# The experts' second product in fp32 instead of three bf16 products of high and low parts

## The chip, the cores and the metric

The kernel runs on all 8 cores of one Trainium2 chip, each core with two of the 16 samples and no exchange between them. The metric is the device time in microseconds of the slowest core; the value given is the median of several executions.

## The reference

The reference is a chain of four layers on x of 16 x 128 x 128 (fp32): a rotation by two angles, a small adapter with a layer norm, an attention block with 16 heads of width 8 and a feed-forward of width 512, and a mixture of 8 experts of which each token takes two. Only the last one is touched:

```
h_flat = h.reshape(-1, D)                                   # D = 128
probs = softmax(h_flat @ router_w); gates, idx = top_k(probs, 2)
gates = gates / gates.sum(-1, keepdims=True)
combine = zeros((N, E)).at[arange(N)[:, None], idx].add(gates)
hid  = relu(einsum('nd,edf->nef', h_flat, exp_w1) + exp_b1)  # 8 experts, f = 512
eout = einsum('nef,efd->ned', hid, exp_w2) + exp_b2
y = einsum('ned,ne->nd', eout, combine)
return x + y
```

## The kernel before, in words

Each core has two samples (NB = 2) of 128 tokens, so every activation is a tile of 128 partitions. The program is written by engine: in each block, functions are defined and then called in an order written out by hand, and semaphores connect them. SyncE loads everything at the start; each expert's two weight matrices come as one transfer, and the second sample's attention bias comes between experts 3 and 4. GpSimd issues no DMA; it takes inverse roots and subtractions.

The attention runs as eight steps of four heads each. For each, TensorE multiplies queries by keys in fp32 (`scores`, L688), VectorE adds the bias and takes minima of the negated scores (`maxima`, L1078, two calls per step), ScalarE takes exponentials (`exps`, L437), TensorE turns them (`transposes`, L701), ScalarE copies to bf16 (`turned_high`, L443), VectorE subtracts (`turned_low`, L1086) and TensorE multiplies by the values (`context`, L715 to L717). Then, per sample, come `context_normed` (L1096), the output product, the feed-forward (`ff_up` L750, `ff_down` L757, both fp32) and the style norm.

The experts run as 16 units n, unit n being expert n % 8 of sample n // 8. For a unit TensorE runs `expert_up(n)`: four groups of 128 hidden columns, each three bf16 products (L791 to L793) of the high and low parts of weights and input. `hidden(n)` takes it out of one of three PSUM banks, with bias: on ScalarE for even n (L489, four instructions with Relu), on VectorE for odd n (L1205, one instruction over 512 columns, without the Relu). ScalarE's `hidden_high(n)` (L498) makes the bf16 high part, with the Relu for odd n. `hidden_low(n)` subtracts: on GpSimd for even n (L329), on VectorE for odd n (L1215). `expert_down(n)` (L808 to L810) is four chunks of three bf16 products into one of two banks, and VectorE's `gated_sum(n)` (L1225) adds it to the result with its gate. The hidden tiles have four slots.

The second matrix of each expert is split too: VectorE makes the high part (`weights2_high`, L1190, eight calls strewn between maxima and later steps), and the low part is made on GpSimd for experts 0 and 2 (L321) and on VectorE for the other six (`weights2_low`, L1196). The first matrix is split by ScalarE (L416) and GpSimd (L315); this stays. A down block before waits for w2_low, for hide_low and for the gated sum two units earlier. The up blocks run one to four units ahead of the down blocks; the order of TensorE's queue is at the end of its block, and the change does not alter the order of what stays. The second sample enters the experts through `style_in(1)`, `style_stats(1)`, `mixture_in(1)` and `mixture_low(1)`, which stand in the queues between the units.

Of the kernel before, what the change touches and what calls it, by code (L numbers as in the profile page):

```python
# [13 lines left out]
ALU = mybir.AluOpType  # L14
# [20 lines left out]
FF = 512  # L35
# [46 lines left out]
def build(nc, xT, bias, mask, idx, vecs, mats, smls, experts, out):  # L82
    with ExitStack() as ctx:
# [150 lines left out]
        s_w2_high, s_w2_low_pool, s_w2_low_dve = sem("s_w2_high"), sem("s_w2_low_pool"), sem("s_w2_low_dve")  # L234
        s_eu, s_hid_act, s_hid_dve = sem("s_eu"), sem("s_hid_act"), sem("s_hid_dve")
        s_high, s_low_pool, s_low_dve = sem("s_high"), sem("s_low_pool"), sem("s_low_dve")
# [15 lines left out]

        def wait_low(engine, n):

            engine.wait_ge(s_low_pool if on_act(n) else s_low_dve, count(n))

        def low_on_dve(e):

            return e % 2 == 1 or e >= E // 2
# [26 lines left out]
        def _(pool):  # L286
# [30 lines left out]
            def weights2_low(e):  # L317
                if low_on_dve(e):
                    return
                pool.wait_ge(s_w2_high, e + 1)  # L320
                pool.tensor_tensor(w2_low[:, e, :], w_sb[:, e, FF:], w2_high[:, e, :], ALU.subtract).then_inc(s_w2_low_pool, 1)  # L321

            def hidden_low(n):

                slot = n % SLOTS
                pool.wait_ge(s_high, n + 1)
                if n >= SLOTS:
                    pool.wait_ge(s_ed, n - SLOTS + 1)
                pool.tensor_tensor(hide_low[:, slot, :], hide[:, slot, :], hide_high[:, slot, :], ALU.subtract).then_inc(s_low_pool, 1)  # L329

# [15 lines left out]
            weights2_low(0)  # L346
            weights2_low(2)
# [11 lines left out]
            hidden_low(0)  # L359
            inverse_root(3, 1)  # L360
            hidden_low(2)
            inverse_root(4, 1)
            hidden_low(4)
            hidden_low(6)
            hidden_low(8)
            hidden_low(10)
            hidden_low(12)
            hidden_low(14)

        @block.scalar  # L370
        def _(act):
# [109 lines left out]
            def hidden(n):  # L481
# [3 lines left out]
                if n >= SLOTS:  # L485
                    wait_low(act, n - SLOTS)
# [4 lines left out]

            def hidden_high(n):

                slot = n % SLOTS
                act.wait_ge(s_hid_act if on_act(n) else s_hid_dve, count(n))
                if n >= SLOTS:
                    act.wait_ge(s_ed, n - SLOTS + 1)
                act.activation(hide_high[:, slot, :], hide[:, slot, :], ACT.Copy if on_act(n) else ACT.Relu).then_inc(s_high, 1)  # L498
# [53 lines left out]
            hidden_high(0)  # L552
            hidden_high(1)
            hidden(2)
            gates_turned(0)
            hidden_high(2)
            hidden_high(3)
            hidden(4)
            style_in(1)
            hidden_high(4)  # L560
            hidden_high(5)
            hidden(6)
            mixture_high(1)
            hidden_high(6)
            hidden_high(7)
            route_exp(1)
            hidden(8)
            hidden_high(8)
            hidden_high(9)
            hidden(10)  # L570
            hidden_high(10)
            hidden(12)
            hidden_high(11)
            hidden_high(12)
            hidden_high(13)
            hidden(14)
            gates_turned(1)
            hidden_high(14)
            hidden_high(15)

        @block.tensor
        def _(pe):
# [323 lines left out]
        def _(dve):  # L906
# [281 lines left out]
            def weights2_high(e):  # L1188
                dve.wait_ge(s_w[e], 16)
                dve.tensor_copy(w2_high[:, e, :], w_sb[:, e, FF:]).then_inc(s_w2_high, 1)  # L1190

            def weights2_low(e):
                if not low_on_dve(e):
                    return
                dve.wait_ge(s_w2_high, e + 1)
                dve.tensor_tensor(w2_low[:, e, :], w_sb[:, e, FF:], w2_high[:, e, :], ALU.subtract).then_inc(s_w2_low_dve, 1)  # L1196

            def hidden(n):
# [280 lines left out]
```

## Time and profile before

| | |
|---|---|
| median of 3 runs | 89.76 us (89.49 to 89.95) |
| profiled execution: span of the slowest core (core 2) | 86.7 us |
| profiled execution: its own device time | not given apart from its span; the median lies 3.1 us above the span |
| spans of the 8 cores | 85.6 to 86.7 us |
| TensorE busy | 69.3 us (80%), 654 products |
| VectorE busy | 66.8 us (77%), 247 instructions |
| ScalarE busy | 55.5 us (64%), 142 instructions |
| GpSimd busy | 31.3 us (36%), 44 instructions |
| DMA | 8.78 MB, nearly all in the first 31 us |

The profile is one execution, on its slowest core. Products of TensorE are pipelined, so a record is longer than the distance to the next start; the distance is what a queue of them costs. The granted clock is given as a share of 2.4 GHz. L numbers are lines of the kernel.

### The profile page before, as it was taken

To read this page: it belongs to the slowest core of one execution; us is meant where nothing else is said; L and a number is where in the kernel's file an instruction comes from. 1 tells how busy PE (TensorE), PEld (TensorE's weight loads), DVE (VectorE), ACT (ScalarE), POOL (GpSimd) and SP (SyncE) were. 2 spreads that over 40 slices of the span, in tenths; PEclk is the share of its full clock that TensorE was granted. 3 is DMA by queue.
4 is the path that set the end of the run, shared out by engine and by line. 5 is a ranking of instruction groups with operands and counts; after the bars stand their busy time and mean duration, and the time that the engine had idled before them with its cause. 6 is when DMAs were issued, how large, how long until landed. Compare 5 with 4: busy or idle time off the path is not lost.

```text
span 86.7 us, 1958 instructions; the slowest of 8 cores (85.6 to 86.7 us)
## 1 busy us (share of the span) xinstructions
PE 69.3 (80%) x654; PEld 54.9 (63%) x654; DVE 66.8 (77%) x247; ACT 55.5 (64%) x142; POOL 31.3 (36%) x44
## 2 busy tenths in 40 slices
PE   0008999699996499959889956899999899959990
PEld 0008778473373085638769615899989789949870
DVE  3775338765999699998786774765989999999960
ACT  6007851867559999976733952588699469868600
POOL 7020033339957003700952083004515705514500
PEclk9999999999999999995555597556999999999999
DMA  0889999999999810000000000000000000000001
GB/s 1 134 217 326 298 321 350 293 378 316 334 351 333 272 28 0 0 4 0 0 8 0 0 0 0 0 0 0 8 0 0 0 0 8 27 4 8 0 4 30
DMA packets 2905, 8.78 MB, mean 101 GB/s; under 512 B 592, under 2 KB 976, under 8 KB 2640
## 3 DMA queue, kind: packets, MB, share of 16 engines
q1 hardware_dynamic: 2896, 8.67, 32.4%
q8 instruction: 5, 0.08, 0.5%
q14 instruction: 4, 0.03, 0.1%
HBM read 8.54 MB, written 0.13 MB: 100 GB/s over the span
## 4 chain that ended last, share of the span: by engine, by line
PE 54%; DVE 17%; ACT 9%; issue 7%; DMA 5%; POOL 3%; SPq 1%; DVEq 0%
DMA sml_sb<-in_smls 5%; PE bank L791 5%; PE bank L808 5%; PE bank L793 4%; PE bank L792 4%; ACT probs L437 4%; PE bank L688 4%; PE bank L810 4%; PE bank L809 4%; DVE negs L1078 3%; PE bank L757 3%; POOL rstd L298 3%; PE bank L701 3%; PE bank L750 2%; ACT pT_high L443 2%
## 5 line engine op out<-in xcount | busy, mean ns | idle before, releaser
L329 POOL TENSOR_TENSOR hide_low<-hide,hide_high 128x512 bf16<-128x512 f32 x8 | 9.3, 1167 | 13.1 <-ACT hide_high L498 9.7
L791 PE MATMUL bank<-hT_high,w_high 128*128 128x128 bf16 x64 | 13.0, 237 | 0.0
L792 PE MATMUL bank<-hT_low,w_high 128*128 128x128 bf16 x64 | 13.0, 237 | 0.0
L793 PE MATMUL bank<-hT_high,w_low 128*128 128x128 bf16 x64 | 13.0, 237 | 0.0
L298 POOL TENSOR_TENSOR rstd<-var,neghalf 128x1 f32<-128x1 f32 x10 | 5.8, 583 | 19.1 <-DVE var L1024 19.1
L808 PE MATMUL bank<-w_high,hide_high 128*128 128x128 bf16 x64 | 11.5, 219 | 1.4 <-issue 1.2
L498 ACT ACTIVATE hide_high<-hide 128x512 bf16<-128x512 f32 x16 | 9.9, 626 | 3.8 <-DVE hide L1205 3.1
L437 ACT ACTIVATE probs<-negs,negmax 128x128 f32<-128x128 f32 x32 | 10.2, 391 | 2.5 <-DVE negmax L1078 2.5
L810 PE MATMUL bank<-w_high,hide_low 128*128 128x128 bf16 x64 | 11.5, 219 | 0.0
L809 PE MATMUL bank<-w_low,hide_high 128*128 128x128 bf16 x64 | 11.5, 219 | 0.0
L315 POOL TENSOR_TENSOR w_low<-w_sb,w_high 128x512 bf16<-128x512 f32 x8 | 9.0, 1158 | 6.0 <-ACT w_high L416 6.0
L688 PE MATMUL bank<-k_bd,q_g 128*128 128x512 f32 x16 | 9.7, 688 | 0.8 <-DVE k_bd L1061 0.8
L489 ACT ACTIVATE hide<-bank,vec_sb 128x128 f32<-128x128 f32 x32 | 9.1, 367 | 0.9 <-PE bank L793 0.9
L808 PEld LDWEIGHTS bank<-w_high,hide_high 128*128 128x128 bf16 x64 | 6.2, 97 | 2.3 <-issue 2.0
L1078 DVE CUSTOM_DVE_ANT_0 negs<-bank,bias_sb 128x128 f32<-128x128 f32 x32 | 7.2, 280 | 0.0
L791 PEld LDWEIGHTS bank<-hT_high,w_high 128*128 128x128 bf16 x64 | 6.8, 107 | 0.4 <-DVE hT_low L1158 0.2
L793 PEld LDWEIGHTS bank<-hT_high,w_low 128*128 128x128 bf16 x64 | 6.9, 108 | 0.0
L792 PEld LDWEIGHTS bank<-hT_low,w_high 128*128 128x128 bf16 x64 | 6.9, 107 | 0.0
L1086 DVE TENSOR_TENSOR pT_low<-bank,pT_high 128x512 bf16<-128x512 f32 x8 | 5.3, 685 | 1.6 <-ACT pT_high L443 1.6
L701 PE MATMUL bank<-mat_sb,probs 128*128 128x128 f32 x32 | 5.4, 315 | 1.3 <-DVE pT_low L1086 1.3
L416 ACT ACTIVATE w_high<-w_sb 128x512 bf16<-128x512 f32 x8 | 4.9, 625 | 2.3 <-DMA w_sb<-in_experts 2.2
L1215 DVE SCALAR_TENSOR_TENSOR hide_low<-hide,hide_high 128x512 bf16<-128x512 f32 x8 | 6.3, 793 | 0.0
(195 smaller groups left out, 184.6 us busy)
## 6 DMA issues: line engine op xcount, KB each, us to landing
w_sb<-in_experts SPq DMA_DIRECT2D x8, 512.0 KB, 15.0
bias_sb<-in_bias SPq DMA_DIRECT2D x2, 1024.0 KB, 12.3
mat_sb<-in_mats SPq DMA_DIRECT2D x1, 640.0 KB, 6.9
mat_sb<-in_mats SPq DMA_DIRECT2D x1, 580.0 KB, 20.3
mat_sb<-in_mats SPq DMA_DIRECT2D x1, 256.0 KB, 4.4
x_sb<-in_xT SPq DMA_DIRECT2D x1, 256.0 KB, 5.1
sml_sb<-in_smls SPq DMA_DIRECT2D x1, 192.0 KB, 19.9
sml_sb<-in_smls SPq DMA_DIRECT2D x1, 168.0 KB, 4.6
```

The costliest lines, as they stand in the source:

```text
L329: pool.tensor_tensor(hide_low[:, slot, :], hide[:, slot, :], hide_high[:, slot, :], ALU.subtract).then_inc(s_low_pool, 1)
L437: ins = act.activation(probs[:, b, h, :], negs[:, g, j, :], ACT.Exp, scale=-1.0, bias=negmax[:, b, h:h + 1])
L489: ins = act.activation(hide[:, slot, col], P[n % UP_BANKS][:, col], ACT.Relu, bias=vec("exp_b1", e * FC + c, 1))
L498: act.activation(hide_high[:, slot, :], hide[:, slot, :], ACT.Copy if on_act(n) else ACT.Relu).then_inc(s_high, 1)
L688: pe.matmul(score_bank(s)[:, :], q_g[:, b, g, :], k_bd[:, b, :, :].rearrange("p j k -> p (j k)"), start=False, stop=True).then_inc(s_score, 1)
L791: pe.matmul(bank[:, col], w1_high[:, e, col], hT_high[:, b, :], start=True, stop=False)
L792: pe.matmul(bank[:, col], w1_high[:, e, col], hT_low[:, b, :], start=False, stop=False)
L793: ins = pe.matmul(bank[:, col], w1_low[:, e, col], hT_high[:, b, :], start=False, stop=True)
L808: pe.matmul(down_bank(n), hide_high[:, slot, tok], w2_high[:, e, col], start=(c == 0), stop=False)
L809: pe.matmul(down_bank(n), hide_high[:, slot, tok], w2_low[:, e, col], start=False, stop=False)
L810: ins = pe.matmul(down_bank(n), hide_low[:, slot, tok], w2_high[:, e, col], start=False, stop=(c == FC - 1))
L1078: ins = dve.tensor_tensor_reduce(negs[:, g, j, :], score_bank(s)[:, j * S:(j + 1) * S], bias_sb[:, b, h, :], -1.0, 3e38, ALU.add, ALU.min, ...
```

## The change

The second product reads `hide` and the second half of `w_sb` as they are, in fp32: four products per unit. The bf16 copies of the second weights and of the hidden tile, the functions that make them and their semaphores go. VectorE's `hidden` now takes the Relu itself, in four instructions. `hidden(n)` on both engines waits for down block n - 4, as the slot is now read by TensorE itself. A down block waits for the expert's transfer, for `hidden(n)` and for the gated sum two units earlier. In the diff below, the first part declares the tiles, the second is ScalarE's, the third TensorE's and the last VectorE's; left out are the removed functions of GpSimd (`weights2_low`, two calls, and `hidden_low`, eight) and of VectorE (`weights2_high`, eight calls, `weights2_low`, six, `hidden_low`, eight), and the removed calls of `hidden_high` (16).

```diff
-        w1_high, w1_low, w2_high, w2_low = [sb(n, [128, E, FF], BF16) for n in ("w1_high", "w1_low", "w2_high", "w2_low")]
+        w1_high, w1_low = [sb(n, [128, E, FF], BF16) for n in ("w1_high", "w1_low")]
         SLOTS = 4
         hide = sb("hide", [128, SLOTS, FF])
-        hide_high, hide_low = sb("hide_high", [128, SLOTS, FF], BF16), sb("hide_low", [128, SLOTS, FF], BF16)
...
             def hidden(n):
                 e, slot = n % E, n % SLOTS
                 act.wait_ge(s_eu, n + 1)
                 if n >= SLOTS:
-                    wait_low(act, n - SLOTS)
+                    act.wait_ge(s_ed, n - SLOTS + 1)
...
-            def hidden_high(n):
-                slot = n % SLOTS
-                act.wait_ge(s_hid_act if on_act(n) else s_hid_dve, count(n))
-                if n >= SLOTS:
-                    act.wait_ge(s_ed, n - SLOTS + 1)
-                act.activation(hide_high[:, slot, :], hide[:, slot, :], ACT.Copy if on_act(n) else ACT.Relu).then_inc(s_high, 1)
...
             def expert_down(n):
                 e, slot = n % E, n % SLOTS
-                pe.wait_ge(s_w2_low_dve if low_on_dve(e) else s_w2_low_pool,
-                           sum(1 for other in range(e + 1) if low_on_dve(other) == low_on_dve(e)))
-                wait_low(pe, n)
+                pe.wait_ge(s_w[e], 16)
+                wait_out_of_bank(pe, n)
                 if n < 2:
                     pe.wait_ge(s_pt_low, STEPS - 1 + n)
                 else:
                     pe.wait_ge(s_sum, n - 2 + 1)
                 for c in range(FC):
-                    col, tok = slice(c * D, (c + 1) * D), slice(c * S, (c + 1) * S)
-                    pe.matmul(down_bank(n), hide_high[:, slot, tok], w2_high[:, e, col], start=(c == 0), stop=False)
-                    pe.matmul(down_bank(n), hide_high[:, slot, tok], w2_low[:, e, col], start=False, stop=False)
-                    ins = pe.matmul(down_bank(n), hide_low[:, slot, tok], w2_high[:, e, col], start=False, stop=(c == FC - 1))
+                    tok = slice(c * S, (c + 1) * S)
+                    ins = pe.matmul(down_bank(n), hide[:, slot, tok], w_sb[:, e, FF + c * D:FF + (c + 1) * D], start=(c == 0),
+                                    stop=(c == FC - 1))
                 ins.then_inc(s_ed, 1)
...
             def hidden(n):
                 e, slot = n % E, n % SLOTS
                 dve.wait_ge(s_eu, n + 1)
                 if n >= SLOTS:
-                    dve.wait_ge(s_high, n - SLOTS + 1)
-                    wait_low(dve, n - SLOTS)
-                dve.tensor_tensor(hide[:, slot, :].rearrange("p (c s) -> p c s", c=FC),
-                                  P[n % UP_BANKS][:, :].rearrange("p (c s) -> p c s", c=FC),
-                                  vec("exp_b1", e * FC, FC).unsqueeze(2).to_broadcast([128, FC, S]), ALU.add).then_inc(s_hid_dve, 1)
+                    dve.wait_ge(s_ed, n - SLOTS + 1)
+                for c in range(FC):
+                    col = slice(c * S, (c + 1) * S)
+                    ins = dve.tensor_scalar(hide[:, slot, col], P[n % UP_BANKS][:, col], vec("exp_b1", e * FC + c, 1), 0.0,
+                                            ALU.add, ALU.max)
+                ins.then_inc(s_hid_dve, 1)
```

## Rows read from the trace of the kernel before

**Rows 1.** The page: span, busy time by engine, granted clock in 40 slices.

```profile
span 86.7 us, 1958 instructions; the slowest of 8 cores (85.6 to 86.7 us)
PE 69.3 (80%) x654; PEld 54.9 (63%) x654; DVE 66.8 (77%) x247; ACT 55.5 (64%) x142; POOL 31.3 (36%) x44
...
PEclk9999999999999999995555597556999999999999
```

**Rows 2.** Busy time by stretch: us, PE, PEld, DVE, ACT, POOL busy, PEclk, DMA.

```profile
55.05:60.39 5.34, 5.34 (x46) 5.31 (x46) 3.61 (x12) 3.80 (x12) 1.16 (x1) 0.55 0.00 0
60.39:84.21 23.82, 22.23 (x358) 20.61 (x355) 22.26 (x53) 16.52 (x43) 9.23 (x9) 1.00 0.02 5
22.10:37.80 15.70, 12.65 (x99) 7.54 (x97) 14.71 (x81) 14.11 (x43) 6.76 (x6) 1.00 0.52 176
```

**Rows 3.** The chain that ended last, 22 to 24 us: start, us, what.

```profile
22.39 0.20 DVE negs L1078
...
23.33 0.65 issue
23.98 0.12 DVE w_high L1190
```

**Rows 4.** ScalarE in order of time, first exponentials: start, us, instruction, idle before.

```profile
24.84 2.45 ACT L437 ACTIVATE probs<-negs,negmax 128x128 f32<-128x128 f32 x8 [0.93 <-DVE negmax L1078]
```

**Rows 5.** The chain that ended last, 35 to 38 us.

```profile
35.34 0.69 DVE w_high L1190
...
36.48 0.24 DVE rsum L1096
...
37.86 0.67 PE bank L743 x2
```

**Rows 6.** Line 1190, the casts of the second weights: ns min, median, max.

```profile
L1190 DVE CAST w_high<-w_sb x8: 411/416/1304, 22.9 to 46.9; 128x512 bf16<-128x512 f32 x8
```

**Rows 7.** TensorE on core 0 in order of time; then line 757 on core 2.

```profile
58.34 0.22 PE L792 MATMUL bank<-hT_low,w_high 128*128 128x128 bf16 x1
58.39 0.22 PE L793 MATMUL bank<-hT_high,w_low 128*128 128x128 bf16 x1
58.45 1.11 PE L757 MATMUL bank<-mat_sb,ff 128*128 128x128 f32 x8
...
L757 PE MATMUL bank<-mat_sb,ff x16: 275/421/582, 47.0 to 60.2; 128*128 128x128 f32 x16
```

**Rows 8.** TensorE in order of time, around four waits in the expert stage.

```profile
63.59 0.28 PE L763 MATMUL bank<-mat_sb,nrm 128*128 128x128 f32 x1
64.05 0.22 PE L808 MATMUL bank<-w_high,hide_high 128*128 128x128 bf16 x1 [0.17 <-issue]
...
67.46 0.22 PE L810 MATMUL bank<-w_high,hide_low 128*128 128x128 bf16 x1
67.90 0.39 PE L767 MATMUL bank<-mat_sb,hT 128*128 128x8 f32 x2 [0.23 <-DVE hT L1152]
...
69.71 0.22 PE L793 MATMUL bank<-hT_high,w_low 128*128 128x128 bf16 x1
70.04 0.22 PE L808 MATMUL bank<-w_high,hide_high 128*128 128x128 bf16 x1
...
76.01 0.22 PE L793 MATMUL bank<-hT_high,w_low 128*128 128x128 bf16 x1
77.28 0.22 PE L808 MATMUL bank<-w_high,hide_high 128*128 128x128 bf16 x1 [1.05 <-issue]
```

**Rows 9.** Costliest groups of the page: ScalarE's high parts and VectorE's low parts.

```profile
L498 ACT ACTIVATE hide_high<-hide 128x512 bf16<-128x512 f32 x16 | 9.9, 626 | 3.8 <-DVE hide L1205 3.1
...
L1215 DVE SCALAR_TENSOR_TENSOR hide_low<-hide,hide_high 128x512 bf16<-128x512 f32 x8 | 6.3, 793 | 0.0
```

**Rows 10.** Line 1011, a tensor_scalar from PSUM: ns min, median, max.

```profile
L1011 DVE TENSOR_SCALAR x2T<-bank,ada x2: 410/410/411, 16.4 to 21.4; 128x128 f32<-128x128 f32 x2
```

**Rows 11.** VectorE groups by form, 22 to 40 us: busy, mean ns.

```profile
L1190 DVE CAST w_high<-w_sb 128x512 bf16<-128x512 f32 x6 | 4.0, 679 | 0.0
...
L1196 DVE TENSOR_TENSOR w_low<-w_sb,w_high 128x512 bf16<-128x512 f32 x2 | 1.4, 676 | 0.0
```

More of the change, by code:

```diff
@@ L251, in wait_out_of_bank @@
             engine.wait_ge(s_hid_act if on_act(n) else s_hid_dve, count(n))
[L253 to L259, printed above, removed]
         block = ctx.enter_context(nc.Block())
@@ L315, in weights_low @@
                 pool.tensor_tensor(w1_low[:, e, :], w_sb[:, e, 0:FF], w1_high[:, e, :], ALU.subtract).then_inc(s_w_low, 1)
[L317 to L323, printed above, removed]
-                slot = n % SLOTS
-                pool.wait_ge(s_high, n + 1)
-                if n >= SLOTS:
-                    pool.wait_ge(s_ed, n - SLOTS + 1)
-                pool.tensor_tensor(hide_low[:, slot, :], hide[:, slot, :], hide_high[:, slot, :], ALU.subtract).then_inc(s_low_pool, 1)
             def residual_b2(b):
@@ L358, in _ @@
             inverse_root(4, 0)
-            hidden_low(0)
             inverse_root(3, 1)
-            hidden_low(2)
             inverse_root(4, 1)
[L363 to L368, printed above, removed]
         @block.scalar
@@ L1186, in gate_shares @@
                 dve.tensor_scalar(gates[:, b, :], weight[:, b, :], share[:, b:b + 1], None, ALU.mult).then_inc(s_gates, 1)
[L1188 to L1196, printed above, removed]
             def hidden(n):
@@ L1202, in hidden @@
                 if n >= SLOTS:
-                    dve.wait_ge(s_high, n - SLOTS + 1)
-                    wait_low(dve, n - SLOTS)
-                dve.tensor_tensor(hide[:, slot, :].rearrange("p (c s) -> p c s", c=FC),
-                                  P[n % UP_BANKS][:, :].rearrange("p (c s) -> p c s", c=FC),
-                                  vec("exp_b1", e * FC, FC).unsqueeze(2).to_broadcast([128, FC, S]), ALU.add).then_inc(s_hid_dve, 1)
-            def hidden_low(n):
-                slot = n % SLOTS
-                dve.wait_ge(s_high, n + 1)
-                if n >= SLOTS:
-                    dve.wait_ge(s_ed, n - SLOTS + 1)
-                dve.scalar_tensor_tensor(hide_low[:, slot, :], hide[:, slot, :], 0.0, hide_high[:, slot, :], ALU.max, ALU.subtract
-                                         ).then_inc(s_low_dve, 1)
+                    dve.wait_ge(s_ed, n - SLOTS + 1)
+                for c in range(FC):
[3 more added lines that the diff above has]
+                ins.then_inc(s_hid_dve, 1)
             def gated_sum(n):
@@ L1263, in _ @@
             maxima(1, 0)
-            weights2_high(0)
-            weights2_high(1)
             maxima(0, 1)
@@ L1269, in _ @@
             maxima(1, 2)
-            weights2_high(2)
-            weights2_low(1)
             keys(1)
@@ L1280, in _ @@
             residual_in(1)
-            weights2_high(3)
             turned_low(2)
@@ L1287, in _ @@
             maxima(1, 6)
-            weights2_high(4)
             context_normed(0)
@@ L1292, in _ @@
             maxima(1, 7)
-            weights2_high(5)
             turned_low(4)
-            weights2_low(3)
             turned_low(5)
@@ L1305, in _ @@
             context_scaled(1)
-            weights2_low(4)
-            weights2_low(5)
-            weights2_high(6)
             ff_gated(0)
             attended(1)
-            weights2_high(7)
             ff_gated(1)
             attended_stats(1)
-            weights2_low(6)
             ff_residual(0)
@@ L1320, in _ @@
             deviation(3, 0)
-            weights2_low(7)
             attended_normed(1)
@@ L1341, in _ @@
             ff_normed(1)
-            hidden_low(1)
             hidden(5)
@@ L1348, in _ @@
             style_centred(1)
-            hidden_low(3)
             mixture_in(1)
@@ L1353, in _ @@
             mixture_low(1)
-            hidden_low(5)
             gated_sum(3)
@@ L1358, in _ @@
             gated_sum(4)
-            hidden_low(7)
             gated_sum(5)
@@ L1366, in _ @@
             hidden(11)
-            hidden_low(9)
             gated_sum(8)
             hidden(13)
-            hidden_low(11)
             gated_sum(9)
             gated_sum(10)
-            hidden_low(13)
             hidden(15)
@@ L1377, in _ @@
             gated_sum(12)
-            hidden_low(15)
             gated_sum(13)
```

22 lines of the change are left out of this document (removed).

## The prediction

> **What bounds the kernel now.** I read the page first. TensorE is busy 80% of an 86.7 us span and VectorE 77% [rows 1], so neither is the bound everywhere, and the span has to be read by stage. The clock row shows TensorE at full clock in the first half, near half from slice 19 to slice 28, and full again to the end [rows 1].
>
> The view by stretches gives three regimes [rows 2]. From 22.1 to 37.8 us (scores, maxima, exponentials) VectorE is busy 14.7 of 15.7 us and ScalarE 14.1; DMA still runs. From 55.05 us the experts start: 5.3 us in which TensorE is full at a mean clock of 0.55, then 23.8 us at clock 1.00 with TensorE busy 22.2 and VectorE 22.3. The casts and subtractions that the change removes lie in the first of these stretches and in the last. What lies between them (context, feed-forward) also holds six of the removed VectorE instructions, and there the chain of waits names other work.
>
> The chain of waits then says which removed instructions set the end. Near 23.3 us it has 0.65 us with nothing to show, a piece of a w2 cast, and no maximum [rows 3]. The ScalarE timeline shows the same from its side: the exponentials of the second group waited 0.93 us for VectorE [rows 4]. At 35.34 us it has 0.69 us of cast, and the reciprocal starts only at 36.48, which stands ahead of the last maxima and so of TensorE's next product at 37.86 [rows 5]. A cast normally takes 0.42 us, but up to 1.30 [rows 6]: that longest one runs beside a GpSimd subtraction of the first weights.
>
> **The change part by part.**
>
> *Attention stretch.* Gone are eight casts and six subtractions on VectorE, two subtractions on GpSimd. After the first four maxima (about 23.0) the second group's scores are ready, so without the two casts (23.0 to 24.3) its maxima start at once, and ScalarE's wait of 0.93 us [rows 4] goes. ScalarE then has work without a break through three groups of exponentials, the second sample's queries and two copies, all of which move ahead by it. The cast and subtraction at 26.0 delay the keys of sample 1; with them gone the keys are ready before the queries, so they take nothing back. I take 0.9 us. At 35.34 us the cast costs 1.14 us before the reciprocal [rows 5], but the reciprocal needs the last context product of sample 0, which TensorE finishes near 36.0 (an estimate: some 0.5 us of context products behind the scores); that product is late next, so only 0.5 of the 1.14 goes. Sum: -1.4 us. The casts and subtractions at 31.8, 38.6 and after 44 us run while VectorE would wait for ScalarE or TensorE: zero, and if that cover were gone they would be worth 0.4 to 0.7 us each. The floor of the term is the second gain alone, -0.5; its ceiling for the range is -2.0.
>
> The Trainium skill, SBUF — State Buffer, section "SBUF: two separate sides", says that VectorE and GpSimd share a port pair as an exclusive lock, so that one fully blocks the other. The 1.30 us against 0.42 us [rows 6] agrees.
>
> *Second product on TensorE.* Per unit twelve bf16 products become four fp32 ones, and the trace shows an fp32 product as two records. The nearest rows are exact in shape: the feed-forward's second product, fp32, 128x128 by 128 columns. On core 0 at full clock, its eight records fill 1.11 us behind the bf16 ones [rows 7]; a record at full clock lasts 0.28 at least, so seven spacings take 0.83, and with one more the block occupies 0.94 us (0.89 where fp32 stands ahead of it, as the spacing is 0.11 and only the first is longer). The bf16 records start each 0.055 us [rows 7], twelve in 0.67 us. Eleven of the 16 down blocks follow bf16 work, five follow fp32: 11 x 0.27 + 5 x 0.22 = +4.1 us, all in the stretch at full clock. Bounds: 16 x 0.22 = 3.5 and 16 x 0.27 = 4.3.
>
> The Trainium skill, FP8 and Floating Point Precision, section "TensorE Precision Notes", gives true fp32 four passes through the array. Against three bf16 products that is a third dearer, a rule that speaks against this change; by it alone the term is an estimate of 16 x 0.22 = 3.5 us. The spacing in the rows agrees.
>
> *Waits of TensorE that go.* In the stretch at full clock 29 blocks of 0.67 us are 19.4 of 23.8 us [rows 2]. Of the rest, four gaps are waits: 0.34 us before down block 1, 0.38 before the router, 0.27 before down block 5, 1.21 before down block 9 [rows 8] (from the last start shown and the spacing to the next start; 0.11 for the fp32 turn ahead of block 1). Down blocks 1, 5 and 9 wait for hidden_low, which is behind hide_high on ScalarE (0.63 us each) and 0.68 us and more on VectorE [rows 9]. All three go. The router's goes because TensorE arrives later: +0.2 us per down block. Sum -2.2 us.
>
> *What is added on VectorE.* hidden for odd units turns from one 512-column instruction into four of 128 columns with a scalar operand. A tensor_scalar from PSUM took 0.41 us alone [rows 10]; the maxima, queued, add 0.20 us each to the chain [rows 3]. Four are 0.85 to 1.6 us; I take 1.2 (queued, but with a scalar operand), against 0.6 now: +0.6 x 8 = 4.8 us busy. Gone on VectorE are eight hide_low, 6.3 us [rows 9], so VectorE is not loaded more. ScalarE loses sixteen copies, 9.9 us [rows 9], GpSimd its eight subtractions: neither is the bound, so zero by themselves. No DMA changes, and no queue is passed by a moved instruction.
>
> *The new wait.* hidden(n) now waits for down block n-4, since hide itself is read by TensorE. On VectorE, queued behind hidden(5) are the second sample's style statistics, and behind hidden(7) hT_low, for which up block 8 waits; both stand about 1 us later than their inputs. I count 0.3 us before up block 8. At the end hidden(15) waits for down block 11 and holds gated_sum(11), for which down block 13 waits: 0.2 us. Together +0.5, from 0 to 1.5; no row shows this wait, so the value is the slack left when I lay the blocks out in order with the durations above. The even units' hidden on ScalarE waits likewise, with 2 us of lead: zero.
>
> *Sum.* -1.4 + 4.1 - 2.2 + 0.5 = **+1.0 us**. The tail (last sum, output DMA) stays. The page's execution has a span of 86.7 us, 3.1 below the median of 89.76; I leave what lies around the span as it is. So the span becomes 87.7 and the median 89.76 + 1.0 = **90.8 us**.
>
> **The rivals.**
>
> *A. The vector relief is worth more (faster).* VectorE is busy 94% of the attention stretch [rows 2]. If its queue, and not ScalarE or the context product, sets the pace there, all removed VectorE time of that stretch comes off: casts of 4.0 and subtractions of 1.4 us [rows 11] instead of my 1.4. The case decides when 1.5 us more than mine come off, since then +1.0 has turned into -0.5. For all 5.4 it gives 90.8 - 4.0 = 86.8 us, for a bit under half of the rest, 1.8, it gives 89.0. Against it: ScalarE is 90% busy beside it, and the context product ends only at 36.0. Chance 0.11.
>
> *A2. An fp32 product is no dearer than two bf16 ones (faster).* If the two records of a product took 0.055 us each, a down block would be 0.44 us and the term 16 x (0.44 - 0.67) = -3.7 instead of +4.1: TensorE would then wait for the others, and no more than the gaps and the block time could go, 83 to 86 us. The spacing of 0.11 [rows 7] excludes it for this shape: chance 0.01. The Trainium skill, Perfetto Trace Analysis, section "Engine Utilization", halves the output rate for an FP32_LOW_HIGH product; read as the price of the whole product, that would be this case.
>
> *B. The gains meet the price (no change).* The new waits don't form and fp32 blocks cost 3.5: 3.5 - 2.2 - 1.4 = -0.1, 89.7; with half of the waits 89.9. Chance 0.25. The clock can bring the same: core 0 is at full clock at 58.45, while core 2 has a mean of only 0.55 to 60.39 [rows 2, 7], though both start the experts near 55.1. If the slowest core came up as core 0 did, that is about 0.9 us; it can as well go the other way elsewhere.
>
> *C. The experts become a ring (slower by more).* Hidden waits for down, down for the gated sum, the gated sum stands behind hidden on VectorE. If a four-part hidden takes 1.6 us and each later odd unit holds its down block by 0.2 to 0.3, that is +1.5 to 2: 92.5 us. Chance 0.15.
>
> *D. The change doesn't do what it says*, for instance fp32 runs at another number of records: under 0.01, as all fp32 rows of 128 columns have two.
>
> **How the numbers follow.** Forecast (+0.5 to +2 us) 0.48, A 0.12, B 0.25, C 0.15. About 0.5%, 0.45 us, is what can be told from no change. Faster: A, and the lower edge of B, 0.14. Same: most of B and a little of the forecast, 0.24. Slower: 0.62. The range leaves out the far part of A and of C: 89.2 to 92.2 us.
>
> **What would show it.** After: down blocks of eight records, 0.89 to 0.95 us each at full clock; TensorE nearly without gaps from 60 us on; the attention part ending about 1.4 us earlier, so that the first up block starts near 53.6 us; the stretch from it to the last product near 31.5 us instead of 29.2; the cast gone from the chain, and the exponentials in one row. I am wrong if the first up block starts before 52.5 or after 54.6 us, if fp32 blocks differ from 0.9 us by over 0.05, or if gaps of over 1.5 us in sum are left in the expert stage.

## The result, and the profile after

The changed kernel takes 91.36 us (median of 4 runs, 90.97 to 93.16) against 89.86 us (89.49 to 90.61) for the kernel before beside it: a ratio of 1.0139 [1.0081, 1.0196], slower by some 1.25 us. Some executions of every kernel fall into a slower state (the 93.16 here), and the medians in this document include them while the ratios leave them out. Two further sets of runs of the same kernel, each beside the kernel before, gave 1.0079 [1.0038, 1.0120] and 1.0139 [1.0100, 1.0178]. The mean of the three is 1.012, or +1.1 us.

The profiled execution took 90.97 us at a span of 89.1, so 1.9 us lie around the span. In the executions of the kernel before that ran beside the experiments it is 1.96 to 2.07 us. The 3.1 us that the forecast left around the span come from setting a short execution beside a median: the slowest core's span is on average 87.4 to 87.8 us before, by set of runs, not 86.7, and 88.7 to 89.4 us after.

The page of after (its slowest core, core 5), beside [rows 1]:

```profile
span 89.1 us, 1782 instructions; the slowest of 8 cores (86.7 to 89.1 us)
PE 72.1 (81%) x590; PEld 57.6 (65%) x590; DVE 54.4 (61%) x249; ACT 46.3 (52%) x126; POOL 18.8 (21%) x34
...
PEclk9999999999999985999985895559999999999999
...
L748 PE MATMUL bank<-w_sb,hide 128*128 128x128 f32 x128 | 17.1, 280 | 0.1
L454 ACT ACTIVATE hide<-bank,vec_sb 128x128 f32<-128x128 f32 x32 | 9.2, 370 | 13.3 <-PE bank L748 7.0
...
L1135 DVE TENSOR_SCALAR hide<-bank,vec_sb 128x128 f32<-128x128 f32 x32 | 9.0, 343 | 5.7 <-PE bank L748 4.8
```

VectorE, ScalarE and GpSimd are relieved by 12.4, 9.2 and 12.5 us and the kernel is slower all the same: TensorE has 2.8 us more on this core, and 1.9 more on core 2 (71.2 us), where its clock did not fall in the attention part. Both engines that write the hidden tile now wait for the down block (L748), which they did for 7.0 and 4.8 us.

To compare like with like I take core 2, the core of the rows of before. Busy time by stretch (columns as in [rows 2]):

```profile
60.39:84.21 23.82, 23.63 (x270) 22.51 (x269) 15.43 (x61) 8.10 (x28) 1.01 (x2) 1.00 0.01 3
...
22.10:37.80 15.70, 14.02 (x102) 8.53 (x100) 11.91 (x77) 13.88 (x42) 5.07 (x5) 1.00 0.55 189
```

In the expert stage TensorE is busy 23.63 of 23.82 us instead of 22.23, and VectorE 15.43 instead of 22.26. In the attention stretch VectorE falls from 14.71 to 11.91 us, while TensorE rises to 14.02.

The attention part, ScalarE on core 2 in order of time (start, us, instruction, idle before):

```profile
25.33 2.45 ACT L402 ACTIVATE probs<-negs,negmax 128x128 f32<-128x128 f32 x8 [0.17 <-DVE negmax L1017]
```

The wait of [rows 4], 0.93 us, is down to 0.17. The first copy of the probabilities, in the kernel before and then in the changed kernel, on core 2:

```profile
28.72 1.09 ACT L443 ACTIVATE pT_high<-bank 128x512 bf16<-128x512 f32 x2
```

```profile
29.21 1.08 ACT L408 ACTIVATE pT_high<-bank 128x512 bf16<-128x512 f32 x2
```

From the first exponentials to this copy it is 6.08 us before (22.64 to 28.72) and 5.32 after (23.89 to 29.21). Further on, the chain of waits of core 2 runs over TensorE's scores up to the last context product and then over the reciprocal; there is no cast in it, where [rows 5] had 0.69 us of one:

```profile
35.27 0.86 PE bank L629 x2
36.13 0.01 PE bank L656
...
36.46 0.06 DVE rsum L1035
...
37.88 0.45 PE bank L684
```

From the copy to the reciprocal it is 7.25 us (29.21 to 36.46), where it was 7.76 (28.72 to 36.48 [rows 5]): 0.5 us less.

The expert stage on core 2, TensorE in order of time. The first up block starts at 53.67 (55.05 before [rows 2]):

```profile
53.67 0.29 PE L732 MATMUL bank<-hT_high,w_high 128*128 128x128 bf16 x1
...
64.88 2.00 PE L748 MATMUL bank<-w_sb,hide 128*128 128x128 f32 x16
66.92 0.39 PE L708 MATMUL bank<-mat_sb,hT 128*128 128x8 f32 x2
67.27 1.13 PE L748 MATMUL bank<-w_sb,hide 128*128 128x128 f32 x8
68.42 0.23 PE L732 MATMUL bank<-hT_high,w_high 128*128 128x128 bf16 x1
69.10 1.11 PE L748 MATMUL bank<-w_sb,hide 128*128 128x128 f32 x8
...
80.98 4.21 PE L748 MATMUL bank<-w_sb,hide 128*128 128x128 f32 x32
```

A down block behind bf16 work is eight records in 1.11 us (69.10); less the last record's 0.28 and with one spacing of 0.11 it takes 0.94 us of TensorE's queue. The waits before down blocks 1, 5 and 9 [rows 8] are gone. The router (66.92) still comes 0.20 us late and up block 8 (68.42) 0.18 us late. VectorE shows why (same columns):

```profile
63.82 1.13 DVE L1135 TENSOR_SCALAR hide<-bank,vec_sb 128x128 f32<-128x128 f32 x4 [2.10 <-PE bank L748]
...
66.52 0.34 DVE L1091 TENSOR_SCALAR hT<-h3c,rstd,style_b 128x128 f32<-128x128 f32 x1 [0.44 <-POOL rstd L287]
66.78 0.34 DVE L1146 SCALAR_TENSOR_TENSOR acc<-bank,gates,acc 128x128 f32<-128x128 f32 x1
67.05 1.11 DVE L1135 TENSOR_SCALAR hide<-bank,vec_sb 128x128 f32<-128x128 f32 x4
68.08 0.28 DVE L1097 TENSOR_TENSOR hT_low<-hT,hT_high 128x128 bf16<-128x128 f32 x1
...
80.74 1.12 DVE L1135 TENSOR_SCALAR hide<-bank,vec_sb 128x128 f32<-128x128 f32 x4 [1.39 <-PE bank L748]
81.79 0.34 DVE L1146 SCALAR_TENSOR_TENSOR acc<-bank,gates,acc 128x128 f32<-128x128 f32 x1
```

Hidden of unit 5 (63.82) waits 2.10 us for down block 1, and behind it in VectorE's queue stand sample 1's style statistics and its hT, for which the router waits. Hidden of unit 7 (67.05) stands ahead of hT_low, for which up block 8 waits. At the end hidden of unit 15 (80.74) waits 1.39 us for down block 11 and holds back the gated sum of unit 11 (81.79), for which down block 13 waits: the 32 records from 80.98 on contain a hole. How large it is, the experiments show below.

The same over all eight cores. Each entry is a distance between two starts that TensorE's records in order of time give on each core, as a mean of the cores; the first starts at the first product of sample 0's keys, the others at the first product of up blocks 0 and 8.

| us | before | after, three executions | forecast of the difference |
|---|---|---|---|
| keys to up block 0 | 37.67 | 36.37, 35.84, 36.46 | -1.4 |
| up block 0 to last product | 28.54 | 30.76, 30.78, 30.84 | +2.4 |
| of it, up block 8 to last product | 15.06 | 16.50, 16.50, 16.50 | |

The differences are -1.44 and +2.26 us, +0.8 for a mean core. From up block 8 on all cores agree to 0.01 us. Up blocks 0 to 2 with what follows them up to block 3 take 4.9 us in both kernels, as a mean; from up block 3 to the last product it is 23.60 us before and 25.86 after, so the +2.26 us lie wholly there.

### The profile page after: what moved, and what is told of

It reads as the page before. It is cut to its first block, busy times and chain, and to the rows that moved or that the text cites. A ratio compares the mean times of both kernels' runs of the same rounds, so it can differ in the third digit from the quotient of the medians.

```text
span 89.1 us, 1782 instructions; the slowest of 8 cores (86.7 to 89.1 us)
## 1 busy us (share of the span) xinstructions
PE 72.1 (81%) x590; PEld 57.6 (65%) x590; DVE 54.4 (61%) x249; ACT 46.3 (52%) x126; POOL 18.8 (21%) x34
## 4 chain that ended last, share of the span: by engine, by line
PE 51%; DMA 15%; ACT 11%; DVE 9%; SPq 6%; issue 4%; POOL 2%; DVEq 0%
PE bank L748 16%; DMA w_sb<-in_experts 15%; PE bank L629 7%; ACT probs L402 5%; PE bank L732 5%; PE bank L733 5%; PE bank L734 5%; PE bank L698 3%; POOL rstd L287 2%; ACT pT_high L408 2%; ACT q_g L389 2%; PE bank L691 2%; SPq L263 2%; PE bank L684 1%; DVE pT_low L1025 1%
## 5 line engine op out<-in xcount | busy, mean ns | idle before, releaser
L748 PE MATMUL bank<-w_sb,hide 128*128 128x128 f32 x128 | 17.1, 280 | 0.1
L748 PEld LDWEIGHTS bank<-w_sb,hide 128*128 128x128 f32 x128 | 15.3, 192 | 0.4 <-issue 0.3
L1135 DVE TENSOR_SCALAR hide<-bank,vec_sb 128x128 f32<-128x128 f32 x32 | 9.0, 343 | 5.7 <-PE bank L748 4.8
L629 PE MATMUL bank<-k_bd,q_g 128*128 128x512 f32 x16 | 10.7, 757 | 0.4 <-ACT q_g L389 0.3
L1146 DVE SCALAR_TENSOR_TENSOR acc<-bank,gates,acc 128x128 f32<-128x128 f32 x16 | 5.6, 347 | 3.1 <-PE bank L748 2.5
L642 PE MATMUL bank<-mat_sb,probs 128*128 128x128 f32 x32 | 4.4, 276 | 1.5 <-DVE pT_low L1025 1.5
L629 PEld LDWEIGHTS bank<-k_bd,q_g 128*128 128x128 f32 x16 | 3.5, 231 | 2.9 <-ACT q_g L389 1.5
```

Source lines behind the costliest of these rows:

```text
L629: pe.matmul(score_bank(s)[:, :], q_g[:, b, g, :], k_bd[:, b, :, :].rearrange("p j k -> p (j k)"), start=False, stop=True).then_inc(s_score, 1)
L748: ins = pe.matmul(down_bank(n), hide[:, slot, tok], w_sb[:, e, FF + c * D:FF + (c + 1) * D], start=(c == 0), stop=(c == FC - 1))
L1135: ins = dve.tensor_scalar(hide[:, slot, col], P[n % UP_BANKS][:, col], vec("exp_b1", e * FC + c, 1), 0.0, ALU.add, ALU.max)
```

## The experiments

Each ratio is to the kernel before, run beside it on the same chip.

| kernel | median us | ratio | keys to up 0 | up 0 to last | up 8 to last |
|---|---|---|---|---|---|
| e1, after + casts back | 91.53 | 1.0208 [1.0165, 1.0251] | 37.56 | 30.91 | 16.50 |
| e10, the same again | 91.68 | 1.0221 [1.0172, 1.0271] | 37.99 | 31.18 | 16.50 |
| e2, after, 8 slots | 91.08 | 1.0091 [1.0041, 1.0141] | 36.18 | 29.81 | 16.11 |
| e5, after, one piece | 89.96 | 0.9959 [0.9916, 1.0002] | 36.91 | 29.78 | 16.12 |
| e9, one piece, 8 slots | 90.22 | 1.0039 [1.0000, 1.0079] | 36.86 | 29.72 | 16.11 |
| e7, before with fp32 products alone | 93.90 | 1.0430 [1.0378, 1.0482] | 37.79 | 31.96 | 17.18 |
| e4, before + a fourth product | 91.19 | 1.0152 [1.0106, 1.0198] | 37.72 | 30.26 | 16.13 |
| e3, before, casts moved | 89.00 | 0.9925 [0.9886, 0.9965] | 37.09 | 28.84 | 15.06 |
| e8, before, one call moved | 88.71 | 0.9867 [0.9808, 0.9926] | 37.54 | 27.59 | 13.98 |
| e6, e3 and e8 together | 88.01 | 0.9768 [0.9723, 0.9813] | 36.91 | 27.59 | 13.99 |

### What the casts were worth: e1 and e10

The eight casts and eight subtractions of the second weights are put back at their old places in the changed kernel, as work that nobody reads.

```diff
+            def weights2_high(e):
+                dve.wait_ge(s_w[e], 16)
+                dve.tensor_copy(w2_high[:, e, :], w_sb[:, e, FF:]).then_inc(s_w2_high, 1)
...
             maxima(1, 0)
+            weights2_high(0)
+            weights2_high(1)
             maxima(0, 1)
```

> The changed kernel with the eight casts and eight subtractions of the second weights put back at their old places in VectorE's and GpSimd's queues; nothing reads them. My theory (attention stretch worth 1.4 us, all else of them covered): first up block 1.4 us later, end about 92.7 us, i.e. 3.0 us over the kernel before; the time from the first up block to the last product unchanged at 30.8 us. Rival A (VectorE's queue sets the pace, all 5.4 us count): 3 to 5 us over the changed kernel. Rival (the stretch is paced by ScalarE and TensorE's clock, the casts are covered): no difference to the changed kernel, 91.3 us.

> The changed kernel with the casts and subtractions of the second weights put back, once more, now beside the changed kernel on the same chip, since across two calls the difference was 0.6 to 1.3%. My theory: 1.4 us over the changed kernel's next run. Rival (half of it is given back by TensorE's clock in the feed-forward): 0.6 to 0.8 us.

The changed kernel, run beside e10:

> The changed kernel unaltered, control for the three before it: 1.0 to 1.4% over the kernel before, stretch from up block 8 to the last product 16.50 us.

In the attention part the whole sum comes back: keys to up block 0 takes 37.56 and 37.99 us, against 36.2 as the mean without the casts and 37.67 before. From up block 3 to the last product both take 25.86 us, as the changed kernel does, so there the casts cost nothing. In the time less shows than I expected. e1 takes 91.53 us, not 92.7. e10 takes 91.68 us against 90.66 for the changed kernel beside it, 1.0 us, and by their ratios (1.0221 and 1.0139) 0.7, not 1.4. That is the rival's figure, but not for its reason: from the reciprocal to up block 3, where the clock would give time back, e10 is no shorter. What the spans show is that the mean core of e10 takes 1.3 us longer than that of the changed kernel, and the slowest core 0.8. ScalarE on core 7, e10 first and then the changed kernel (start, us, instruction, idle before):

```profile
23.87 1.28 ACT L415 ACTIVATE probs<-negs,negmax 128x128 f32<-128x128 f32 x4 [1.52 <-DVE negmax L1030]
25.40 1.28 ACT L415 ACTIVATE probs<-negs,negmax 128x128 f32<-128x128 f32 x4 [0.25 <-DVE negmax L1030]
27.18 1.28 ACT L415 ACTIVATE probs<-negs,negmax 128x128 f32<-128x128 f32 x4 [0.50 <-DVE negmax L1030]
```

```profile
23.08 3.80 ACT L402 ACTIVATE probs<-negs,negmax 128x128 f32<-128x128 f32 x12 [1.52 <-DVE negmax L1017]
28.31 1.09 ACT L408 ACTIVATE pT_high<-bank 128x512 bf16<-128x512 f32 x2
```

With the casts the three groups of exponentials have holes of 0.25 and 0.50 us; without them they are one row. Up to the first copy it is 6.02 us with the casts (from 23.87 to 29.89) and 5.23 without (from 23.08 to 28.31). The chain of e10 on core 7 has the second place too:

```profile
36.51 0.69 DVE w_high L1142
37.20 0.45 issue
37.65 0.24 DVE rsum L1048
```

The casts by themselves, on core 2 of e10 (ns min, median, max):

```profile
L1142 DVE CAST w_high<-w_sb x8: 411/419/1310, 25.0 to 47.5; 128x512 bf16<-128x512 f32 x8
```

The dead work has the durations of [rows 6], the long one among them, beside the same GpSimd subtractions. The Trainium skill, SBUF — State Buffer, section "SBUF: two separate sides", has VectorE and GpSimd take a shared port pair in turn, the loser waiting out the other's instruction. The 1310 ns agree: that cast starts at 36.69, 0.14 us after a GpSimd subtraction (36.55 to 37.72), and ends 0.28 us after it, where a cast with GpSimd idle takes 0.42.

### What the new wait costs: e2, e5, e9

e2 is the changed kernel with `SLOTS = 8`, so that hidden waits for down block n - 8. e5 has VectorE's hidden in one 512-column instruction again, with the Relu of the odd units left out. e9 is both.

```diff
-        SLOTS = 4
+        SLOTS = 8
```

```diff
-                for c in range(FC):
-                    col = slice(c * S, (c + 1) * S)
-                    ins = dve.tensor_scalar(hide[:, slot, col], P[n % UP_BANKS][:, col], vec("exp_b1", e * FC + c, 1), 0.0,
-                                            ALU.add, ALU.max)
-                ins.then_inc(s_hid_dve, 1)
+                dve.tensor_tensor(hide[:, slot, :].rearrange("p (c s) -> p c s", c=FC),
+                                  P[n % UP_BANKS][:, :].rearrange("p (c s) -> p c s", c=FC),
+                                  vec("exp_b1", e * FC, FC).unsqueeze(2).to_broadcast([128, FC, S]), ALU.add).then_inc(s_hid_dve, 1)
```

> The changed kernel with eight hidden slots in place of four, so hidden(n) waits for down block n-8 and hardly waits. My theory (the new wait costs 0.3 us before down block 13 and a little of the router's 0.2 and up block 8's 0.18): 0.3 to 0.6 us faster than the changed kernel, the gap before down block 13 gone. Rival C (the ring of slots costs 1.5 us or more): 1.5 us faster. Rival (TensorE is the bound, the ring costs nothing): same as the changed kernel within 0.2 us.

> The changed kernel with VectorE's hidden as one instruction over 512 columns again, which leaves the Relu out for the odd units. My theory (TensorE is the bound, and the four-part hidden of 1.12 us costs only where unit 15 holds the gated sum ahead of down block 13): the gap of 0.30 us there goes, no more, so 0.2 to 0.5 us faster than the changed kernel. Rival C (ring of slots through VectorE): 1 us or more faster. Rival (TensorE alone): no difference.

> The changed kernel with both eight slots and VectorE's hidden in one instruction (Relu left out for odd units). Each alone took 0.39 us from the stretch up block 8 to last product (16.50 to 16.11). My theory (both remove the same wait, and what is left is TensorE's own work): 16.0 to 16.1, no second 0.39. Rival C (a ring in which each part counts): 15.7 or less.

The changed kernel, run beside e5:

> The changed kernel unaltered, as a control beside the next three on the same chip and for comparison with the kernel with casts put back. All theories: 1.2 to 2.0% over the kernel before, first up block to last product 30.5 to 31.2 us.

The last four down blocks on core 2 of e2, and then of e5 (start, us, instruction):

```profile
79.65 3.84 PE L748 MATMUL bank<-w_sb,hide 128*128 128x128 f32 x32
```

```profile
82.73 3.84 PE L748 MATMUL bank<-w_sb,hide 128*128 128x128 f32 x32
```

Both take 3.84 us where the changed kernel took 4.21: the hole before down block 13 is 0.37 us, and either a slot that is free or a shorter hidden closes it. Around the router e2 has no hole either; on core 2:

```profile
64.15 2.00 PE L748 MATMUL bank<-w_sb,hide 128*128 128x128 f32 x16
65.99 0.29 PE L708 MATMUL bank<-mat_sb,hT 128*128 128x8 f32 x2
66.13 1.14 PE L748 MATMUL bank<-w_sb,hide 128*128 128x128 f32 x8
```

From the 16 records to the next down block takes 1.98 us instead of 2.39. From up block 3 to the last product, where all cores run at full clock, the changed kernel takes 25.86 us, e2 and e9 24.90 and e5 25.13. So the ring of slots costs 1.0 us, of which 0.4 before down block 13 and 0.6 around the router and up block 8. The shorter hidden alone gives back all but the 0.2 us by which up block 8 of e5 still comes late. With eight slots it adds nothing (e9 is at e2's 24.90), as it should if both remedies act on one wait.

In the time e5 is 1.1 us faster than the changed kernel beside it (0.9959 against 1.0079), twice the 0.2 to 0.5 us that I expected and the figure that I had given to rival C; e9 is 0.9 us faster (1.0039 against 1.0139). Of e5's gain 0.7 us are the stretch. e2 shows 0.3 us only, 1.0091 against the mean of 1.012, with an interval that reaches from 1.004 to 1.014, and had no changed kernel beside it. Its stretches are as short as those of e9, and its slowest core's span is 87.6 us on average, 0.3 above the kernel before. The rest lies around the span: 2.4 to 3.8 us there in e2 and 2.0 to 3.3 in e9, where the kernel before has 2.0 and the changed kernel 1.9. What that time is, the traces do not show.

The changed kernel beside e5, at 1.0079, fell short of the 1.012 to 1.020 expected of it; the one beside e10, at 1.0139, was as expected.

### What fp32 costs with nothing else changed: e7

e7 is the kernel before with the four fp32 products in place of the twelve; hidden waits for down block n - 4 on both engines, and the casts, copies and subtractions and TensorE's waits for them all stay, as work that nobody reads. As before, the copy on ScalarE held the Relu of the odd units, so that Relu is left out of what is computed.

```diff
-                    pe.matmul(down_bank(n), hide_high[:, slot, tok], w2_high[:, e, col], start=(c == 0), stop=False)
-                    pe.matmul(down_bank(n), hide_high[:, slot, tok], w2_low[:, e, col], start=False, stop=False)
-                    ins = pe.matmul(down_bank(n), hide_low[:, slot, tok], w2_high[:, e, col], start=False, stop=(c == FC - 1))
+                    tok = slice(c * S, (c + 1) * S)
+                    ins = pe.matmul(down_bank(n), hide[:, slot, tok], w_sb[:, e, FF + c * D:FF + (c + 1) * D], start=(c == 0),
+                                    stop=(c == FC - 1))
```

> The kernel before with only TensorE's part of the change: the second product in fp32 from the unsplit tiles, and hidden waiting for down block n-4; all casts, high and low parts and the waits for them stay as dead work, and the odd units miss the Relu. My theory (price of the products +4.1 us, partly absorbed in the old waits; nothing given back in the attention): first up block as before, first up block to last product 30.8 to 31.8 us against 28.5, 91.6 to 93 us. What the copies and casts are worth to the changed kernel is then this less 91.2. Rival (the removed copies are worth nothing beside a TensorE that is the bound, and the attention gain is nothing): the same time as the changed kernel.

It is the slowest of all at 93.90 us, above the 93 that I gave it at most: +3.9 us by the ratio. Of these 1.0 us lie around the span (3.0 us there on average, against 2.0 before), for which I have no cause. Keys to up block 0 is as before (37.79), up block 0 to the last product is 31.96, or +3.4. The waits for the low parts are still there, for instance before down block 3 on core 2:

```profile
67.26 1.13 PE L809 MATMUL bank<-w_sb,hide 128*128 128x128 f32 x8 [0.34 <-issue]
```

and its last four blocks take 3.84 us, without the hole. So the fp32 products, with the wait of hidden for down block n - 4 that they bring, cost 3.4 us of the stretch, what the old waits absorb already taken off. Removing copies and casts gives back 1.2 us in the expert stage (31.96 to 30.80), net of the four-part hidden that comes with it, and 1.6 before it (37.79 to 36.23), together 2.7. By the ratios of the two that ran side by side, 1.0430 against 1.0079, it is 3.1 us, but 1.1 of them lie around the span.

### A fourth bf16 product: e4

The kernel before, with the product of the two low parts added in each chunk: 64 more records of 0.055 us, as much TensorE time as the fp32 form would have.

```diff
-                    ins = pe.matmul(down_bank(n), hide_low[:, slot, tok], w2_high[:, e, col], start=False, stop=(c == FC - 1))
+                    pe.matmul(down_bank(n), hide_low[:, slot, tok], w2_high[:, e, col], start=False, stop=False)
+                    ins = pe.matmul(down_bank(n), hide_low[:, slot, tok], w2_low[:, e, col], start=False, stop=(c == FC - 1))
```

> The kernel before with a fourth bf16 product per chunk (low part by low part) in the down blocks: 16 products of 0.055 us in place of 12, 0.89 us per block, nearly what fp32 takes, with all of the old waits and copies kept. It adds a term to the computed sum. My theory (TensorE's time is on the path of the expert stage, and the old waits absorb part of it): +3.6 us of products, of which 1.0 to 1.7 us vanish in the old waits before down blocks 1, 5, 9 and the router, so 91.7 to 92.4 us. If TensorE's time counted fully: 93.3 us. If the stage were paced by VectorE and ScalarE: under 0.7 us slower.

It takes 91.19 us, a little under the 91.7 to 92.4 expected. TensorE's work grows by 64 x 0.055 = 3.5 us, the stretch from up block 0 on by 1.72: half of the added work falls into what had been waiting. The windows view of core 2 has TensorE busy in all of the expert stage:

```profile
60.39:84.21 23.82, 23.71 (x399) 22.80 (x397) 19.69 (x49) 15.82 (x41) 9.63 (x9) 1.00 0.02 5
```

So more than half of the old waits goes when TensorE's own work grows, even with the low parts in place, and e4 costs little more than the change does (1.0152 against 1.012), without its relief of the other engines.

### The waits of the kernel before, without fp32: e3, e8, e6

If the changed kernel gains by removed casts and waits, the kernel before can have part of that by order alone. e3 moves the casts from between the maxima to places where VectorE waits; e8 moves one call, hidden_low of unit 9, ahead of the calls that stood between it and its input; e6 does both.

```diff
             maxima(1, 0)
-            weights2_high(0)
-            weights2_high(1)
             maxima(0, 1)
...
             maxima(1, 3)
+            weights2_high(0)
+            weights2_high(1)
             turned_low(0)
```

```diff
             route(1)
+            hidden_low(9)
             gated_sum(7)
...
             hidden(11)
-            hidden_low(9)
             gated_sum(8)
```

> The kernel before, second product in bf16, with the same casts and subtractions on VectorE, but moved to places where VectorE waits: casts 0 and 1 behind the fourth group's maxima, cast 2 in place of 3, 3 in place of 5, and so on, the last subtraction behind the routing of sample 0. My theory (1.4 us of the gain is the casts standing ahead of maxima, not their work): first up block 1 to 1.4 us earlier, 88.4 to 88.9 us, faster than both kernels. Rival (the work itself counts, VectorE has no free place): no difference to before, or slower as GpSimd's subtractions come later.

> The kernel before with only VectorE's low part of unit 9 moved ahead of the gate shares; the casts of the second weights stay where they were. The two moves together gave 0.977. My theory (they are independent, one in each stage): this one alone takes 1.1 us from the stretch up block 8 to last product (15.06 to 13.99) and nothing from the attention: 0.986 to 0.990 of the kernel before, 88.5 to 88.9 us. Rival (the gain needs the earlier start too): under 0.5 us.

> The bf16 kernel with the casts moved (as the run before), and VectorE's low part of unit 9 made ahead of the gate shares instead of behind hidden(11). My theory (in the kernel before the 1.2 us before down block 9 is a place in VectorE's order, not its work): that gap shrinks to under 0.3 us, hidden(11) comes 0.6 us later and opens at most 0.6 us before up block 14; the stretch from up block 8 to the last product falls from 15.06 to 14.2 to 14.6 us; 88.2 to 88.6 us. Rival (VectorE is the bound of the stage): the gap moves elsewhere whole, stretch unchanged at 15.0.

e3 gives 0.6 us (89.00 against 89.62), a little less than expected (88.4 to 88.9 us). Keys to up block 0 is 0.6 us shorter and not 1 to 1.4. From the first exponentials to the reciprocal e3 gains as much as the changed kernel, and from there to up block 0 it takes 0.4 us longer (17.8 against 17.4), which fits casts that now stand there, though no run separates them. The rest lies ahead of the first exponentials, where executions of one kernel differ by as much. e8 gives 1.2 us by its ratio and 88.71 us, as expected. VectorE on core 2 of e8: the subtraction starts at 73.89, ahead of the gates' normalization (74.75 to 75.62), and the wait of TensorE before down block 9 (1.21 us [rows 8]) is not there; what is late next is up block 14, by 0.13 us (76.17 to 76.36, where a bf16 record comes each 0.055):

```profile
73.89 0.68 DVE L1215 SCALAR_TENSOR_TENSOR hide_low<-hide,hide_high 128x512 bf16<-128x512 f32 x1
74.49 0.34 DVE L1225 SCALAR_TENSOR_TENSOR acc<-bank,gates,acc 128x128 f32<-128x128 f32 x1
```

```profile
76.17 0.22 PE L810 MATMUL bank<-w_high,hide_low 128*128 128x128 bf16 x1
76.36 0.22 PE L791 MATMUL bank<-hT_high,w_high 128*128 128x128 bf16 x1
```

e6 has both gains, 88.01 us, a ratio of 0.9768 [0.9723, 0.9813], a little more than the 88.2 to 88.6 us expected: up block 8 to the last product fell to 13.99 us, below the 14.2 to 14.6. It is the fastest of all, with the arithmetic of the kernel before.

## Why the prediction was right, and where its terms were off

The forecast was 90.8 us, +1.0; measured are +1.25 in the first runs and +1.1 over the three, and 91.36 us lies inside 89.2 to 92.2. The mechanism was right: dearer products on an engine that is nearly always busy, less what casts and waits give back, and a new wait. That the sum came so close is in part luck, as the two terms of the waits were off by 0.6 and 0.5 us in opposite directions. By its steps:

- *Attention stretch, forecast -1.4.* Measured -1.44 on a mean core, and put back by e1 and e10, but not in the parts forecast. Up to the first copy 0.7 us went instead of 0.9. From the copy to the reciprocal exactly the 0.5 forecast went, on each core that stayed at full clock (7.76 to 7.25 us), with the context product next in the chain, as forecast; with the cores whose clock fell it is 0.3 on the mean. From the reciprocal to up block 0 another 0.4 us went (17.8 to 17.4), where I had put zero; whether that is the later casts or the clock stays open. In the metric the term is smaller, 0.7 to 1.0 by e10. The time is that of the slowest core, and without the casts the cores lie further apart: 2.5 to 2.8 us between the fastest and the slowest on average, by set, against 1.8 to 2.2 before and 1.9 to 2.0 in e1 and e10.
- *Fp32 products, forecast +4.1 (3.5 to 4.3).* The last four blocks without a hole take 3.84 us, or 0.92 each without the 0.17 by which the last record outlasts a spacing. The count of the blocks was off: eight follow bf16 work, not eleven, and eight follow fp32, so 8 x 0.27 + 8 x 0.22 gives 3.9. But two of the latter, behind the narrow products of the router and of the bias, take 0.97 and 1.00 us in e2 (66.13 and 79.65), which brings the sum back to 4.1. e7 shows +3.4 in the stretch with the old waits absorbing part. The Trainium skill, FP8 and Floating Point Precision, section "TensorE Precision Notes", counts four passes for true fp32; two records at 0.11 us are four times the 0.055 of a bf16 product, so the trace agrees.
- *Waits that go, forecast -2.2, and the new wait, +0.5.* The two terms together were forecast at -1.7. With the products at +4.1 and the stretch at +2.26 they came to about -1.8. Apart, both were mis-sized. The new wait is worth 1.0 by e2 and e9, twice the 0.5 forecast: 0.4 instead of 0.2 before down block 13, and 0.6 instead of 0.3 around up block 8, where the router's wait, of which I had said that it goes, came back through the same queue. The old waits are then worth 2.8 instead of 2.2, as the small ones went as well: on core 2 of before 0.1 to 0.2 us each ahead of up block 8 and down blocks 3, 14 and 15.
- *VectorE's hidden in four parts, forecast 1.2 us.* Measured 1.12 (63.82, 80.74).
- *Others at zero.* The tail, from the last product on, grew by 0.1 us, and nothing on ScalarE or GpSimd showed as a new wait of TensorE.
- *The signs named ahead.* The first up block starts at 53.7 us on core 2 and at 53.3 to 54.4 on the mean core of the three executions, inside 52.5 to 54.6; on the slowest core, core 5, it starts at 55.4, outside, and that core's clock had fallen to half in the attention part. The gaps left in the expert stage sum to the ring's 1.0 us, under 1.5. The up-to-last stretch on core 2 is 31.2 us, forecast 31.5.

Of the rivals, A is excluded: no more than 1.4 us came off the attention stretch, since TensorE's scores are next in the chain there. A2 is excluded by the blocks of 0.89 to 0.95 us. B, gains meeting the price, needs the new wait gone, and with it gone it holds: e5 is at 0.996, e9 at 1.004. C has its mechanism, but at 1.0 us and not at 2.

## What to carry over

An fp32 product of 128 x 128 x 128 takes four thirds of the TensorE time of its three bf16 products, so putting the fp32 product in place of the three, to relieve other engines, pays only where those set the pace through most of the kernel; here they did so at a few places, and a better order of the same instructions (e6) removed the two largest at no price. When a buffer's reader moves to a later engine, look at what stands behind the writer in its queue: the wait itself held up nothing here, and the statistics and sums queued behind it did.

## What the runs showed of the hardware

On some cores TensorE's granted clock fell to half for a while in the middle of the attention part, at work that other cores did at full clock. The windows view of the changed kernel, core 2 and then core 5, the slowest:

```profile
31.00:36.00 5.00, 4.93 (x54) 3.02 (x53) 4.34 (x29) 5.00 (x17) 1.52 (x2) 1.00 0.04 14
```

```profile
31.00:36.00 5.00, 4.93 (x36) 2.64 (x35) 3.46 (x21) 4.69 (x14) 1.63 (x2) 0.66 0.07 21
```

TensorE is busy 4.93 us in both, at a mean granted clock of 1.00 and of 0.66 of 2.4 GHz, and does 54 records in the one and 36 in the other. From 33 to 35 us the clock of core 5 is 0.50. The chain shows it: the same two score products take 0.86 us on core 2 and 1.71 us on core 5, in this order:

```profile
32.83 0.86 PE bank L629 x2
```

```profile
32.74 1.71 PE bank L629 x2
...
38.04 0.07 DVE rsum L1035
```

From 29 to 31 us, ahead of the fall, TensorE of core 5 had been busy 0.53 of 2.00 us and that of core 2 0.84, and from 31 to 32 us 0.93 and 0.94. From the first copy of the probabilities to the reciprocal the undisturbed core takes 7.25 us (29.21 to 36.46) and core 5 8.96 us (29.08 to 38.04). So 1.7 us on the slowest core, more than the whole effect of the change, go with it. In the profiled executions the mean clock from 31 to 36 us was 0.66 to 0.71 on 8 of 48 cores of the changed kernel and its variants without casts, and on 7 of 64 of the kernels with them, so these runs do not tie it to the change. What sets it off is open; no experiment was made on it.
